# The read-out of a Fourier-operator kernel in 64x32 tiles, eight side by side, on one Trainium2 core

### What is the reference?

```python
v = h @ p_w + p_b                                   # 32 channels per point
for i in range(4):
    v = batch_norm(fourier_layer(v) + einsum('bcxy,cd->bdxy', v, w_w[i]) + w_b[i])
    if i < 3: v = relu(v)
h = squeeze(einsum('bcxy,cu->bxyu', v, q_w) + q_b)  # the read-out
h = h + attention(layernorm(h))
h = h + experts(layernorm(h))
```

### What does the change do?

The stationary operand of the read-out shrinks from 1024 to 256 columns. It now places 8 x positions of a block in 32 output rows: a chunk's 64 matmuls split each 128x64 tile into two halves of 64 partitions (r) and two halves of 32 columns (z), and do with one matmul twice the quarters: quarter q gives output rows z=0, quarter q+2 rows z=1. The two halves of partitions go to two banks, which ScalarE copies (with the bias) and VectorE then adds. A chunk takes 256 columns of two banks, so eight chunks fit in eight banks, and chunk k waits until chunk k-4 has been added. To make the rows of h come out in order, the x positions of the whole kernel are dealt to blocks by eights (`_position`), in constants and input layout alone. Chunks 5, 6 and 7 take other places than before, so the order and the conditions of the last eleven loads change (FREED). GpSimd's memsets for the first two operands wait for the first chunk alone.

```diff
-        v_last.append(v_last[0][0:3] + [area_t[:, 0:QUART]])
-        v_last.append(v_last[0][3:4] + v_last[1][0:3])
+        v_last.append(v_last[1][0:3] + [area_t[:, 0:QUART]])
         v_last.append(v_last[1][3:4] + v_last[2][0:3])
-        READ_BY_ACT = (0, 2, 4, 6, 7)
-        READ_BY_DVE = (1, 3, 5)
-        a_read = pw
+        v_last.append(v_last[2][3:4] + v_last[3][0:3])
+        FREED = ((5, 0, 6), (5, 2, 6), (5, 1, 8), (6, 0, 8), (6, 1, 10), (6, 3, 10), (6, 2, 12), (7, 0, 12), (7, 1, 14), (7, 3, 14),
+                 (7, 2, 16))
+        a_read = pw[:, 0:8 * 32]
...
-            for n, (k, q) in enumerate([(5, 0), (5, 1), (5, 2)] + [(6, q) for q in range(4)] + [(7, q) for q in range(4)]):
-                sp.wait_ge(read_mm, n + 1)
+            for k, q, read in FREED:
+                sp.wait_ge(read_mm, read)
                 load_last(k, q)
...
             for k in range(CHUNKS):
-                for q in range(4):
+                v = [v_last[k][q].rearrange("p (n b e y) -> p n b e y", n=4, b=BQ, e=B2) for q in range(4)]
+                cols = slice(k // 4 * 256, k // 4 * 256 + 256)
+                if k >= 4:
+                    pe.wait_ge(read_dve, k - 3)
+                for q in range(2):
                     if k >= 2:
                         pe.wait_ge(fin_in[k - 2][q], 16)
-                    v = v_last[k][q].rearrange("p (n b e y) -> p n b e y", n=4, b=BQ, e=B2)
+                        pe.wait_ge(fin_in[k - 2][q + 2], 16)
                     for n in range(4):
+                        at = (4 * q + n) * 32
                         for e in range(B2):
-                            at = (4 * q + n) * S
-                            mm = pe.matmul(bank[k][e * S:(e + 1) * S, 0:BQ * S], a_read[:, at:at + S], v[:, n, :, e],
-                                           start=(q == 0 and n == 0), stop=(q == 3 and n == 3))
-                    mm.then_inc(read_mm, 1)
-            pe.wait_ge(read_act, len(READ_BY_ACT))
-            pe.wait_ge(read_dve, len(READ_BY_DVE))
+                            for z in range(2):
+                                for r in range(2):
+                                    rows, to = slice(r * S, (r + 1) * S), e * S + z * 32
+                                    mm = pe.matmul(bank[k % 4 * 2 + r][to:to + 32, cols], a_read[rows, at:at + 32],
+                                                   v[q + 2 * z][rows, n, :, e], start=(q == 0 and n == 0), stop=(q == 1 and n == 3))
+                    mm.then_inc(read_mm, 2)
+            pe.wait_ge(read_dve, CHUNKS)
...
-                act.activation(h[:, c * 256:(c + 1) * 256], bank[k][:, 0:256], ACT.Identity, bias=bnw[:, 12:13])\
+                act.activation(h[:, c * 256:(c + 1) * 256], bank[k % 4 * 2][:, cols], ACT.Identity, bias=bnw[:, 12:13])\
                    .then_inc(read_act, 1)
...
-            for k in READ_BY_ACT[:3]:
+            for k in range(6):
                 read_out(k)
             root_half(1, 0)
-            for k in READ_BY_ACT[3:]:
+            for k in (6, 7):
                 read_out(k)
...
-            for k in READ_BY_DVE:
-                c = READ_ORDER[k]
-                dve.wait_ge(read_mm, 4 * k + 4)
-                dve.tensor_scalar(h[:, c * 256:(c + 1) * 256], bank[k][:, 0:256], bnw[:, 12:13], None, ALU.add)\
-                   .then_inc(read_dve, 1)
-            dve.wait_ge(read_dve, len(READ_BY_DVE))
-            dve.wait_ge(read_act, 3)
+            def read_out(k):
+                c, cols = READ_ORDER[k], slice(k // 4 * 256, k // 4 * 256 + 256)
+                dve.wait_ge(read_act, k + 1)
+                hs = h[:, c * 256:(c + 1) * 256]
+                dve.tensor_tensor(hs, bank[k % 4 * 2 + 1][:, cols], hs, ALU.add).then_inc(read_dve, 1)
+
+            for k in range(6):
+                read_out(k)
+            dve.wait_ge(read_dve, 6)
             norm_rows(0, 1)
-            dve.wait_ge(read_act, len(READ_BY_ACT))
+            for k in (6, 7):
+                read_out(k)
+            dve.wait_ge(read_dve, CHUNKS)
             norm_rows(1, 2)
...
-            pool.wait_ge(read_mm, 4 * 6)
+            pool.wait_ge(read_mm, 4)
             pool.memset(xnT[D:P, :], 1.0).then_inc(rows_set, 1)
-            pool.wait_ge(read_mm, 4 * 7)
             pool.memset(qT[D:P, :], 0.0)
...
+def _position(q, n):
+
+    return n // 8 * 32 + q * 8 + n % 8
```

More of the change, by code:

```diff
@@ L543, in _ @@
                     sp.wait_ge(v_out[c][q], 16 * (PAIRS * LAYERS - 1))
-            sp.dma_start(a_read[:, :], q_x).then_inc(a_in, 16)
+            sp.dma_start(a_read, q_x).then_inc(a_in, 16)
             load_last(2, 0, 1, 2, 3)
@@ L1348, in _ @@
             dve.wait_ge(a_in, 16)
-            link(dve.tensor_scalar(a_read[:, :], a_read[:, :], sc[:, 0:1], None, ALU.mult))
+            link(dve.tensor_scalar(a_read, a_read, sc[:, 0:1], None, ALU.mult))
             link(dve.tensor_scalar(wfield[:, 0:P], ones[:, :], sc[:, 1:2], None, ALU.mult))
@@ L1557, in _constants @@
         for bq in range(BQ):
-            x = (np.arange(XQ)[None, :] - turns * (2 * (bq // 2) + np.arange(XR)[:, None] // 2 % 2)) % XQ * XR + np.arange(XR)[:, None]
+            n = np.arange(XR)[:, None]
+            x = _position((np.arange(XQ)[None, :] - turns * (2 * (bq // 2) + n // 2 % 2)) % XQ, n)
             if turns < LAYERS:
@@ L1616, in _layout @@
     fields = np.zeros((CHUNKS, BQ, B2, XQ, XR, S, 4), f32)
-    fields[..., 0] = x
-    fields[..., 1] = pos.reshape(XQ, XR, 1)
+    place = _position(np.arange(XQ)[:, None], np.arange(XR)[None, :])
+    fields[..., 0] = x.reshape(CHUNKS, BQ, B2, S, S)[:, :, :, place]
+    fields[..., 1] = pos[place][:, :, None]
     fields[..., 2] = pos
@@ L1627, in _layout @@
     wbd = np.zeros((LAYERS, XQ, C, XQ, C), f32)
-    q_x = np.zeros((XQ, C, XR, XQ, XR), f32)
+    q_x = np.zeros((XQ, C, 8, XQ, 8), f32)
     q_b = np.zeros((XQ, C, 2), f32)
@@ L1635, in _layout @@
         wbd[:, q, :, q] = a["L0_tok_w_w"]
-        for n in range(XR):
+        for n in range(8):
             q_x[q, :, n, q, n] = a["L0_tok_q_w"][:, 0]
```

### Where does the old version spend its time?

The page is one execution under the profiler, slowest core; times in us unless marked ns, Lnnn a source line. Parts: engine busy times, 40 slices in busy tenths (PEclk is TensorE's granted clock), DMA queues, the critical chain, the costliest instruction groups (busy, mean ns, idle before and its releaser), DMA issues.

```text
span 1665.6 us, 53291 instructions
## 1 busy us (share of the span) xinstructions
PE 1456.1 (87%) x23654; PEld 1096.8 (66%) x23654; DVE 1071.4 (64%) x1695; ACT 903.1 (54%) x1385; POOL 264.5 (16%) x143
## 2 busy tenths in 40 slices
PE   6889998698799995897899967887999889876998
PEld 6768886267587872566787844676878656665444
DVE  1348888664378886663599876734888815653565
ACT  2234335773477776753677768725777602213664
POOL 1010000770000004830100027501000003000000
PEclk9879999799599997897899988997999989676999
DMA  4015667994269999961599999643999991003440
GB/s 145 2 53 210 230 246 281 406 381 160 84 232 370 355 369 381 421 242 48 186 363 382 363 377 411 261 156 128 326 360 382 354 381 54 1 1 100 164 143 25
DMA packets 160144, 397.08 MB, mean 238 GB/s; under 512 B 12657, under 2 KB 15217, under 8 KB 146865
## 3 DMA queue, kind: packets, MB, share of 16 engines
q1 hardware_dynamic: 109232, 293.07, 48.1%
q10 hardware_dynamic: 50688, 100.67, 16.0%
HBM read 266.70 MB, written 127.01 MB: 236 GB/s over the span
## 4 chain that ended last, share of the span: by engine, by line
PE 77%; DVE 8%; DMA 5%; issue 3%; SPq 3%; ACT 2%; POOL 0%; DVEq 0%; ACTq 0%; POOLq 0%
PE bank L732 15%; PE bank L718 14%; PE bank L679 11%; PE bank L742 6%; PE bank L694 6%; PE bank L709 6%; PE bank L789 3%; PE bank L890 3%; PE bank L913 3%; DMA u_scratch<-area_x 3%; SPq L497 2%; DMA area_o<-u_scratch 2%; PE bank L737 2%; PE bank L658 2%; DVE area_pt L1215 2%
## 5 line engine op out<-in xcount | busy, mean ns | idle before, releaser
L718 PEld LDWEIGHTS bank<-gi,area_pt 96*64 96x64 f32 x4096 | 224.2, 138 | 52.2 <-issue 46.2
L718 PE MATMUL bank<-gi,area_pt 96*64 96x128 f32 x4096 | 238.8, 275 | 5.1 <-ACT area_pt L971 4.1
L1156 DVE COPY area_x<-bank 128x288 f32<-128x288 f32 (+1 forms) x128 | 72.1, 572 | 162.8 <-PE bank L679 110.3
L1174 DVE BATCH_NORM_STATS2 stats<-area_x 128x6 f32<-128x512 f32 x256 | 158.8, 679 | 8.5 <-ACT area_x L977 8.0
L1498 POOL COPY area_s<-area_o 128x1728 f32<-128x1728 f32 x28 | 45.5, 1627 | 711.7 <-PE bank L709 400.8
L1174 DVE BATCH_NORM_STATS2 stats<-area_v 128x6 f32<-128x512 f32 x256 | 158.1, 676 | 0.0
L977 ACT ACTIVATE area_x<-bank,wb_now 128x512 f32<-128x512 f32 x160 | 99.4, 684 | 100.6 <-PE bank L742 62.5
L1156 DVE COPY area_pt<-bank 96x384 f32<-96x384 f32 (+1 forms) x192 | 107.3, 594 | 63.3 <-PE bank L718 49.8
L977 ACT ACTIVATE area_v<-bank,wb_now 128x512 f32<-128x512 f32 x128 | 80.9, 683 | 119.4 <-PE bank L742 70.8
L1524 POOL TENSOR_SCALAR area_o<-area_o,scf 128x512 f32<-128x512 f32 x48 | 99.2, 2069 | 266.1 <-DVEq L1274 248.2
L732 PEld LDWEIGHTS bank<-fyi,area_x 64*128 64x128 f32 x2048 | 119.3, 188 | 29.2 <-issue 20.3
(11 more groups left out here) (194 smaller groups left out, 2540.6 us busy)
## 6 DMA issues: line engine op xcount, KB each, us to landing
area_v<-u_scratch SPq DMA_DIRECT2D x100, 1024.0 KB, 9.9
area_o<-u_scratch SPq DMA_DIRECT2D x57, 1024.0 KB, 11.3
area_x<-u_scratch SPq DMA_DIRECT2D x54, 1024.0 KB, 9.2
u_scratch<-area_v ACTq DMA_DIRECT2D x48, 1024.0 KB, 7.6
u_scratch<-area_x ACTq DMA_DIRECT2D x48, 1024.0 KB, 8.7
area_x<-comb_scratch SPq DMA_DIRECT2D x32, 512.0 KB, 5.1
u_scratch<-area_v SPq DMA_DIRECT2D x12, 1024.0 KB, 7.9
u_scratch<-area_x SPq DMA_DIRECT2D x12, 1024.0 KB, 15.4
```

The costliest lines, as they stand in the source:

```text
L718: mm = pe.matmul(ps[cols, k * P:(k + 1) * P], src[:, 4 * n + k, cols], gi[0:96, h * P:(h + 1) * P], start=True, stop=True)
L1156: return dve.tensor_copy(dst, src)
L1174: dve.bn_stats(stats[:, cols], outs(c, g, bq)).then_inc(stat_done, 1)
```

### What were the times without the change?

| | before |
|---|---|
| time, median of 3 | 1670.3 us (1667.53 to 1670.43) |
| the profiled execution's own time | 1667.45 us |
| its span | 1665.6 us |
| TensorE matmul busy | 1456.1 us (87%) |
| VectorE, ScalarE, GpSimd busy | 1071.4, 903.1, 264.5 us |
| TensorE's share of the chain that ended last | 77% |
| DMA | 397.08 MB, 238 GB/s over the span |

### What happened to the run time?

Run time went down by 0.89%.

The changed kernel takes 1654.66 us (median of 4, 1651.53 to 1657.09) against 1669.84 us before: 15.2 us less, a ratio of 0.9911 with a 95% interval of 0.9890 to 0.9932. Its profiled execution took 1651.53 us with a span of 1649.7 us.

What follows compares the result with a forecast made beforehand. TensorE's read-out matmuls set the end before, the loads after: row sums 17 us earlier, less 2 us for a lower tail clock, gives 15 us off 1669.84 us. Forecast 1655 us, range 1648 to 1661.

Steps and rivals of the forecast that it cites:

- The number of matmuls: In the read-out, the change was said to keep 512 matmuls of 256 columns, now in 64x32 tiles.
- Their price: Each read-out matmul in 64x32 tiles was estimated at most 42 ns, 21.5 us for all, against 114 ns before.
- The loads set the end: In the read-out, TensorE was to overtake the loads, leaving 64 matmuls (2.7 us) for the last chunk after they land.
- When the loads land: With bytes and full DMA queue unchanged, the last quarter of the read-out's data was to land near 1376.5 us.
- Row sums at 1381 us: After the read-out, VectorE's second-half row sums were to begin about 1381 us against 1398.36 us, 17 us less.
- 2 us given back to the clock: After the read-out, TensorE, having waited for loads, was to start the tail at a lower clock, costing 2 us.
- The memsets off the path: GpSimd's memsets were said to lie off the path before and after the change; no time was assigned to them.
- The rival, tiles that overlap no better than the two did: Read-out keeps 58 us, gains a second pass over banks, tail loses its clock: about 1675 us; chance of slower 0.03.

### Why the time was predicted right, by a sum of which several terms were wrong

The main cause of the measured 15.2 us is the one forecast: the eight tiles work side by side, and the read-out's matmuls shrank from 58.16 to 47.40 us. An instruction took 29 ns in place of 114; with the same instructions ordered so that each tile got eight in a row it took 115 ns, and the kernel 1723.87 us. But the prediction reached 1655 us by errors that cancelled, so that the close hit was in part luck.

- **The number of matmuls: wrong.** "512 before and after" mixed two counts. The profile's 512 are instructions, two for each of 256 calls in float32; the change makes 512 calls, so 1024 instructions.
- **Their price: too high.** 42 ns was worked out as an upper bound from the forward transform's 84 ns for twice the columns; a full block ran at 29 ns. Count and price together: 1024 x 29 ns = 29.7 us of matmuls in place of the 21.5 us forecast; with the loads of the last three chunks left out, and reading data already there, the read-out took 32.6 us.
- **The loads set the end: the step that failed.** The prediction said that TensorE overtakes the loads and then waits for them. In the trace it waited for its code: 16.1 us in seven pauses, the first after 222 matmuls and the others after 127 each with their weight loads, five of them of 2.7 to 3.5 us with one packet of 16 KB of code landing in each. TensorE's last matmul came 7.3 us behind the last load. Without waiting for the data of the last three chunks the read-out took 48.8 us, no less; without their loads the pauses fell from about 3 us to 0.3 to 0.7 us. With the loads and without, TensorE went on about 1.4 us after a code packet ended; but the packet began 4.0 to 4.6 us after the burst of matmuls under the loads, and 1.1 to 1.7 us after it without them. So the code stood behind the loads. Before, a block lasted 127 x 114 ns = 14.5 us, and no pause showed; now it lasts 3.68 us. The Trainium skill, page "Runtime: NRT & Kernel Launch", section "Instruction fetch mechanics", states that code comes in blocks of 16 KiB, 256 instructions, through a DMA queue of the sequencer's own while the block before is executed, and that the cost of crossing is mostly hidden. The trace agrees on the size (254 matmuls and weight loads from pause to pause beside the wait instructions, 16.4 KB a packet) and, for this stretch, not on the cost, which was a third of the read-out.
- **When the loads land: 2.5 us early.** 1376.5 us was forecast, and the last packet ended at 1379.0 us (before, at 1377.0 us). SyncE waited up to 9.0 us for the first quarter to come free, since that now needs one and a half chunks read, and the DMA engines fell to 180 GB/s for 6 us. This limit lies close under that of the code: with 128x32 tiles, half the instructions and no pauses, the last data was waited for until 41.9 us after the start, the read-out took 47.5 us all the same, and the kernel 1659.61 us.
- **Row sums at 1381 us: 6 us early.** They began at 1387.27 us, 11.1 us earlier than before, not 17. The hand-over from the last matmul, with the second bank's addition, was priced about right: 0.99 us in place of 0.53.
- **2 us given back to the clock: the wrong way.** No row stood behind the 2 us. TensorE came out of the read-out at a granted clock of 1.00 and held it until 1410 us; the clock didn't suffer from the pauses in this execution. From the row sums to the end the profile is 4.8 us shorter than before, in code that didn't change. A pair of rows shows 2.8 us of that, 32 gate matmuls, first before and then after:

```profile
1501.96 6.98 PE bank L865 x32
```

```profile
1488.89 4.18 PE bank L871 x32
```

  This part isn't the change's to keep: in profiles of three variants (no waits for the last data, 128x32 tiles, the memsets late), where the code behind the row sums is the same, it took 262.4, 265.4 and 265.4 us, and the gate matmuls 4.14, 6.98 and 6.98 us. In all three the granted clock fell to 0.50 within the read-out, for 3.4 to 10.2 us at a time between 1360 and 1392 us; in the changed kernel it didn't. A loss like the one feared exists, but at another place: with 128x32 tiles, where TensorE did wait for loads, the last 64 matmuls of the read-out ran at 0.50 and took 5.66 us, an estimated 2 us more than at 1.00.
- **The memsets off the path: half right.** The two that the change moved cost next to nothing: put back at their old conditions, they left the read-out at 47.7 us, and the row sums began 1.0 us after TensorE's last matmul, as in the changed kernel; the time, 1658.73 us, has an interval that overlaps with the changed kernel's. The last two, which the change left alone, start behind TensorE's last matmul and do lie on the path: a 16-element operation on the chain lasts until the first of them ends (1389.84 us), 1.35 us in place of 0.17 us, and 1.81 us in the kernel before. The changed kernel's memset, and then the operation in its chain:

```profile
1386.33 3.51 POOL L1542 MEMSET area_o<- 64x4096 f32 x1 [35.25 <-PE bank L796]
```

```profile
1388.52 1.35 DVE stats L1339
```

In sum: 17 us were forecast up to the row sums and 11.1 came, 2 us were to be given back and 4.8 came on top in the profile. Of the measured gain about 10 us are the read-out's (10.8 us of matmuls less 0.5 us of hand-over); its start was 0.8 us earlier, which the change doesn't explain, and the rest can't be told apart from how executions differ in the clock.

The rival, tiles that overlap no better than the two did, fell with the 29 ns. The Trainium skill, page "TensorEngine Tiling (Array Packing)", sections "Tiling Modes" and "Key Properties", counts eight tiles of 64x32 against two of 128x64 and states that different tiles load weights and multiply in parallel. The trace agrees: 114 to 29 ns per instruction is the fourfold that two tiles to eight would give, as long as instructions for different tiles stand close together in the program (with eight in a row on one tile it was 115 ns).

### What carries over to other kernels?

Before small tiles are priced, count instructions, not calls, and work out how long a block of code then lasts (here 127 matmuls with their weight loads): if that is less than it takes to get the next block through DMA engines full of data (here 6.4 to 7.2 us from block to block, against about 4 us with idle ones), code sets the pace. A row of equal bursts with "issue" between them, at a count that fits no loop of the program, is what this looks like. And when several limits lie within a few us of each other (code, loads, the tiles themselves), the removal of the top one buys only the distance to the next.

### What did the runs show of the hardware that was not expected?

- TensorE starts matmuls out of the program's order, within limits. The two instructions of a float32 call go to one tile and stand next to each other, so in the program four in a row read one operand (x, then pt). Behind a pause of the changed kernel, the starts alternate by two:

```profile
1374.21 0.37 PE L796 MATMUL bank<-area_x,pw 64*32 64x256 f32 x1 [3.49 <-issue]
1374.21 0.41 PE L796 MATMUL bank<-area_pt,pw 64*32 64x256 f32 x2
1374.23 0.41 PE L796 MATMUL bank<-area_x,pw 64*32 64x256 f32 x2
```

  Eight start within 0.05 us, and the next eight about 0.22 us after. But this doesn't reach far: with eight in a row on one tile, 29 ns an instruction became 115 ns.
- A scalar operation of VectorE can last until GpSimd's running memset ends. In the kernel before, the 16-element operation that began at 1391.41 us took 3.10 us and ended with the memset of 1390.97 us and 3.51 us; alone it takes 0.17 us. With the multiplication of the 128x32 variant it was 3.17 us for 256 columns beside a memset, and 0.29 us without one (at 1377.88 us). The reductions and tensor-tensor operations beside memsets kept their 1.22 us.
- The start of the read-out, behind 1.3 ms of unchanged work, lay between 1338.88 and 1346.37 us in six profiles of the changed kernel and its variants.
